# Expert and gate biases added by VectorE out of PSUM instead of one-row matmuls; the output-bias matmul padded to 128 rows

## The diff under test

The expert bias eb2 and the gate bias gb are sent as 128 equal rows within the packed weights. VectorE adds them while it reads PSUM: the logits into a small SBUF tile `glog` ahead of the softmax, and the second expert layer's output into `h2b`, from which ScalarE takes the relu with the gate's weight. The matmul of the output bias contracts over 128 rows: rows 5 to 127 of `topwT` are ones, and those of the bias matrix are zeros. The tensor `rpk` and its DMA are dropped.

```diff
-        topwT = sb("topwT", [NE + 1, P])
+        topwT = sb("topwT", [P, P])
-        out_bias = rpk[:, 0:D]
-        eb2_row, gb_row = rpk[0:1, D:2 * D], rpk[0:1, 2 * D:2 * D + NE]
+        out_bias = w("rows")
+        eb2, gb = w("eb2"), w("gb")
...
         def p_first(pe, m):
-                nc.tensor.matmul(logits, xn2T[:, c, :], gW[:, c, :], start=(c == 0), stop=False)
-            nc.tensor.matmul(logits, onerow[:], gb_row, start=False, stop=True)
+                nc.tensor.matmul(logits, xn2T[:, c, :], gW[:, c, :], start=(c == 0), stop=(c == KD - 1))
...
         def d_gmax(dve, m):
             dve.wait_ge(s1_done, m.n + 1)
-            nc.vector.tensor_reduce(gmax[:, 0:1], logits, AX_X, ALU.max).then_inc(gmax_step, 1)
-            dve.wait_ge(gmax_step, 2 * m.n + 1)
+            wait(dve, gex_ready, m.n)
+            nc.vector.tensor_tensor(glog[:], logits, gb, ALU.add).then_inc(gmax_step, 1)
+            dve.wait_ge(gmax_step, 3 * m.n + 1)
+            nc.vector.tensor_reduce(gmax[:, 0:1], glog[:], AX_X, ALU.max).then_inc(gmax_step, 1)
+            dve.wait_ge(gmax_step, 3 * m.n + 2)
             nc.vector.tensor_scalar(gmax[:, 1:2], gmax[:, 0:1], -1.0, None, ALU.mult).then_inc(gmax_step, 1)
         def a_first(act, m):
-            nc.scalar.activation(gex[:], logits, ACT.Exp, bias=gmax[:, 1:2]).then_inc(gex_ready, 1)
+            nc.scalar.activation(gex[:], glog[:], ACT.Exp, bias=gmax[:, 1:2]).then_inc(gex_ready, 1)
...
         def p_second(pe, m):
             for e in range(NE):
-                o = e2_out[:, e * EH2:(e + 1) * EH2]
-                nc.tensor.matmul(o, e1T[:, e, :], eW2[:, e, :], start=True, stop=False)
-                last = nc.tensor.matmul(o, onerow[:], eb2_row[:, e * EH2:(e + 1) * EH2], start=False, stop=True)
+                last = nc.tensor.matmul(e2_out[:, e * EH2:(e + 1) * EH2], e1T[:, e, :], eW2[:, e, :],
+                                        start=True, stop=True)
...
+        def d_h2b(dve, m):
+            dve.wait_ge(e2_done, m.n + 1)
+            wait(dve, h2_ready, m.n)
+            nc.vector.tensor_tensor(h2b[:], e2_out, eb2, ALU.add).then_inc(h2b_ready, 1)
         def a_h2(act, m):
-            act.wait_ge(e2_done, m.n + 1)
+            act.wait_ge(h2b_ready, m.n + 1)
-                last = nc.scalar.activation(h2[:, s], e2_out[:, s], ACT.Relu, scale=topw[:, e:e + 1])
+                last = nc.scalar.activation(h2[:, s], h2b[:, s], ACT.Relu, scale=topw[:, e:e + 1])
...
         # VectorE's slots
                 if g == 0:
                     node(d_gtop, dve, st, 3)
+                    node(d_h2b, dve, st, 3)
```

More of the change, by code:

```diff
@@ L58, in weight_columns @@
                         ("eW1", KD * NE * EH1), ("eW2", NE * EH2), ("eW3", KD * D), ("gW", KD * NE),
-                        ("b2", D), ("b1", KD), ("sb1", KD), ("sb2", 1), ("eb1", NE), ("eps", 1)):
+                        ("b2", D), ("eb2", NE * EH2), ("gb", NE), ("rows", D), ("b1", KD), ("sb1", KD), ("sb2", 1), ("eb1", NE), ("eps", 1)):
         out[name] = (at, width)
@@ L62, in weight_columns, with build @@
     return out, at
-def build(nc, edges, x, src, dst, weight, base, packed, rows_packed, xn, out):
+def build(nc, edges, x, src, dst, weight, base, packed, xn, out):
     T = x.shape[0] // P
@@ L116, in build @@
         wpk = sb("wpk", [P, WCOLS])
-        rpk = sb("rpk", [NE + 1, 2 * D + NE])
         xt = sb("xt", [P, 2, D])
@@ L138, in build @@
         inv = sb("inv", [P, 1])
+        glog = sb("glog", [P, NE])
         gmax = sb("gmax", [P, 2])
+        h2b = sb("h2b", [P, D])
         gex = sb("gex", [P, NE])
@@ L149, in build @@
         ident = sb("ident", [P, P])
-        onerow = sb("onerow", [1, P])
         zero = sb("zero", [P, 1])
@@ L224, in build @@
         s1_ready, e1_ready, s2_done, e2_done, s2_ready = (sem(s) for s in ("s1_ready", "e1_ready", "s2_done", "e2_done", "s2_ready"))
+        h2b_ready = sem("h2b_ready")
         h2_ready, h2T_done, topwT_done, h2T_ready, topwT_ready = (sem(s) for s in ("h2_ready", "h2T_done", "topwT_done", "h2T_ready", "topwT_ready"))
@@ L530, in d_gmax @@
             dve.wait_ge(s1_done, m.n + 1)
-            nc.vector.tensor_reduce(gmax[:, 0:1], logits, AX_X, ALU.max).then_inc(gmax_step, 1)
-            dve.wait_ge(gmax_step, 2 * m.n + 1)
+            wait(dve, gex_ready, m.n)
[3 more added lines that the diff above has]
+            dve.wait_ge(gmax_step, 3 * m.n + 2)
             nc.vector.tensor_scalar(gmax[:, 1:2], gmax[:, 0:1], -1.0, None, ALU.mult).then_inc(gmax_step, 1)
         def a_first(act, m):
-            act.wait_ge(gmax_step, 2 * m.n + 2)
-            nc.scalar.activation(gex[:], logits, ACT.Exp, bias=gmax[:, 1:2]).then_inc(gex_ready, 1)
+            act.wait_ge(gmax_step, 3 * m.n + 3)
+            nc.scalar.activation(gex[:], glog[:], ACT.Exp, bias=gmax[:, 1:2]).then_inc(gex_ready, 1)
             act.wait_ge(s1_done, m.n + 1)
@@ L759, in _ @@
             sp.dma_start(wpk[:], packed).then_inc(weights_landed, 16)
-            sp.dma_start(rpk[:], rows_packed).then_inc(weights_landed, 16)
             def serve(m, first=False):
@@ L804, in _ @@
             nc.scalar.copy(agg[:, 1:KD, :], zero[:].unsqueeze(2).to_broadcast([P, KD - 1, NPAD])).then_inc(agg_zeroed, 1)
-            act.wait_ge(weights_landed, 32)
+            act.wait_ge(weights_landed, 16)
             def slot(st, g):
@@ L833, in _ @@
             nc.tensor.transpose(p_D[0:1, 0:P], bad[:, 3:4], ident[:]).then_inc(bad_turned, 1)
-            pe.wait_ge(weights_landed, 32)
+            pe.wait_ge(weights_landed, 16)
             def slot(edge_st, edge_g):
@@ L899, in _ @@
             nc.vector.memset(before[:], 0.0)
-            nc.vector.memset(onerow[:], 1.0)
             nc.vector.memset(topwT[:], 1.0).then_inc(dve_const, 1)
             dve.wait_ge(dve_const, 3)
-            dve.wait_ge(weights_landed, 32)
+            dve.wait_ge(weights_landed, 16)
             for e in range(1, NE):
@@ L983, in _ @@
                 all_groups(dve, all_windows)
-                node_work(dve, [d_h, d_xb, d_x2, d_xn2, d_gmax, d_gsoft, d_gtop, d_y],
+                node_work(dve, [d_h, d_xb, d_x2, d_xn2, d_gmax, d_gsoft, d_gtop, d_h2b, d_y],
                           lambda eng: eng.wait_ge(rows_used, ALL_GROUPS))
@@ L1022, in column, with across @@
         return np.asarray(a).reshape(-1, P).T
+    def across(a):
+        return np.broadcast_to(np.asarray(a).reshape(1, -1), (P, np.asarray(a).size))
+    rows = np.concatenate([np.asarray(L0_ffn_eb3), np.asarray(L0_ffn_sb3).reshape(1, -1)])
     eW1 = np.asarray(L0_ffn_eW1)
@@ L1029 @@
         chunks(np.asarray(L0_ffn_eW3).reshape(NE * EH2, D)), chunks(L0_ffn_gW),
-        np.broadcast_to(np.asarray(L0_gnn_b2).reshape(1, D), (P, D)), column(L0_gnn_b1), column(L0_ffn_sb1), column(L0_ffn_sb2), column(L0_ffn_eb1),
+        across(L0_gnn_b2), across(L0_ffn_eb2), across(L0_ffn_gb), padded(rows, P, 0), column(L0_gnn_b1), column(L0_ffn_sb1), column(L0_ffn_sb2), column(L0_ffn_eb1),
         np.broadcast_to(np.asarray(L0_gnn_eps).reshape(1, 1), (P, 1))], axis=1)
-    biases = np.concatenate([np.asarray(a).reshape(1, -1) for a in (L0_ffn_eb2, L0_ffn_gb)], axis=1)
-    rows_packed = np.concatenate([
-        np.concatenate([np.asarray(L0_ffn_eb3), np.asarray(L0_ffn_sb3).reshape(1, -1)]),
-        padded(biases, NE + 1, 0)], axis=1)
     def table(a):
@@ L1041 @@
     arrays = {"x": padded(x, T * P, 0), "src": table(src_t), "dst": table(dst_t), "weight": table(wts_t),
-              "base": base, "packed": packed, "rows_packed": rows_packed}
+              "base": base, "packed": packed}
     arrays = {f"in_{n}": np.ascontiguousarray(a) for n, a in arrays.items()}
```

## The computation

```python
xn = layernorm(x)
agg = segment_sum(edge_weight[:, None] * xn[src], dst, 12500)
h = relu(((1 + eps) * xn + agg) @ w1 + b1)
x = x + h @ w2 + b2
z = layernorm(x)
shared = relu(relu(z @ sW1 + sb1) @ sW2 + sb2) @ sW3 + sb3
# 4 experts, 256 -> 128 -> 64 -> 256
e = relu(z @ eW1 + eb1); e = relu(e @ eW2 + eb2); e = e @ eW3 + eb3
gates = softmax(z @ gW + gb); topv, topi = top_k(gates, 2); topw = softmax(topv)
x = x + shared + sum(e[topi] * topw)
```

## Where the time went without the edit

| what | value |
|---|---|
| median of 3 runs | 2437.63 us (2432.29 to 2444.19) |
| the profiled execution's own time: its span | 2435.4 us |
| TensorE matmul busy | 2315.0 us (95%), 14191 instructions |
| TensorE weight load busy | 2099.9 us (86%) |
| VectorE busy | 1194.1 us (49%) |
| ScalarE busy | 569.3 us (23%) |
| GpSimd busy | 1585.9 us (65%) |
| mean granted TensorE clock | 0.819 of full speed |
| chain of work that ended last | TensorE 94%, ScalarE 2%, VectorE 1%, DMA 1%, issue 1% |

### Its profile

How to read it: one execution, slowest core, us unless ns; L and a number is a source line. 1 busy time by engine, 2 the same in 40 slices (tenths; PEclk the granted TensorE clock), 3 DMA queues, 4 the chain that set the end, 5 groups by cost and what they waited for, 6 DMA issues and landing times.

```text
span 2435.4 us, 50046 instructions
## 1 busy us (share of the span) xinstructions
PE 2315.0 (95%) x14191; PEld 2099.9 (86%) x14191; DVE 1194.1 (49%) x5645; ACT 569.3 (23%) x2088; POOL 1585.9 (65%) x1671
## 2 busy tenths in 40 slices
PE   0299999999999999999999999999999999999998
PEld 0289999898989989989898998999989989898996
DVE  7534554454454545445454454544545445444542
ACT  6402222221222212122222221212212222121222
POOL 0577777777676667666666666676766766666710
PEclk9998988787788888787888887878888888778887
DMA  9543444444343334434343343343433433333310
GB/s 366 195 118 112 125 124 124 118 123 119 109 118 107 109 109 116 115 109 116 106 116 112 107 116 110 114 117 105 120 106 110 116 109 115 112 109 110 115 46 14
DMA packets 126853, 287.22 MB, mean 118 GB/s; under 512 B 31813, under 2 KB 69573, under 8 KB 126698
## 3 DMA queue, kind: packets, MB, share of 16 engines
q0 software_dynamic: 79728, 217.82, 31.4%
q1 hardware_dynamic: 45082, 56.23, 7.1%
q10 hardware_dynamic: 2016, 12.85, 1.3%
HBM read 261.07 MB, written 25.69 MB: 118 GB/s over the span
## 4 chain that ended last, share of the span: by engine, by line
PE 94%; ACT 2%; DVE 1%; issue 1%; DMA 1%; ACTq 0%; DVEq 0%
PE p_agg L396 35%; PE p_C L524 10%; PE p_A L661 8%; PE p_A L459 6%; PE p_E L565 6%; PE p_B L518 6%; PE p_E L564 5%; PE p_A L658 4%; PE p_F L442 4%; PE p_A L656 3%; PE p_E L559 2%; PE p_B L514 2%; ACT agg L341 2%; PE p_B L515 2%; PE p_D L423 1%
## 5 line engine op out<-in xcount | busy, mean ns | idle before, releaser
L275 POOL DMA_INDIRECT rows<-xn,idx x1661 | 1583.7, 953 | 742.9 <-issue 468.4
L396 PEld LDWEIGHTS p_agg<-sel,rows 128*128 128x128 f32 x6644 | 914.0, 221 | 23.6 <-DVE sel L388 6.5
L396 PE MATMUL p_agg<-sel,rows 128*128 128x64 f32 x6644 | 908.1, 302 | 9.1 <-DVE sel L388 5.6
L388 DVE TENSOR_SCALAR sel<-iota_f,relc,wc 128x64 f32<-128x64 f32 x1661 | 404.8, 332 | 33.7 <-issue 18.5
L472 DVE TENSOR_TENSOR agg<-p_A,xt 128x256 f32 (+1 forms) x98 | 41.6, 424 | 670.9 <-PE p_A L459 670.9
L524 PE MATMUL p_C<-xn2T,wpk 128*128 128x128 f32 x1568 | 257.8, 335 | 0.0
L524 PEld LDWEIGHTS p_C<-xn2T,wpk 128*128 128x128 f32 x1568 | 249.7, 250 | 0.0
L661 PE MATMUL p_A<-wpk,h2T 128*128 128x256 f32 x392 | 202.0, 670 | 0.0
L661 PEld LDWEIGHTS p_A<-wpk,h2T 128*128 128x128 f32 x392 | 114.3, 321 | 72.6 <-issue 55.2
L565 PE MATMUL p_E<-rpk,onerow 1*128 1x64 f32 x784 | 170.0, 296 | 0.0
L459 PE MATMUL p_A<-wpk,a1T 128*128 128x256 f32 x392 | 169.2, 581 | 0.0
(11 more groups left out here) (106 smaller groups left out, 2186.9 us busy)
## 6 DMA issues: line engine op xcount, KB each, us to landing
rows<-xn,idx POOLq DMA_INDIRECT x1661
agg<-in_x SPq DMA_DIRECT2D x14, 896.0 KB, 7.8
xn<-agg ACTq DMA_DIRECT2D x14, 896.0 KB, 8.3
xnt<-xn SPq DMA_DIRECT2D x98, 128.0 KB
xt<-in_x SPq DMA_DIRECT2D x98, 128.0 KB
out<-y SPq DMA_DIRECT2D x98, 128.0 KB
wpk<-in_packed SPq DMA_DIRECT2D x1, 2057.0 KB
src_i<-in_src SPq DMA_DIRECT2D x1, 833.0 KB, 11.5
```

What stands on the lines that cost most here:

```text
L275: nc.gpsimd.indirect_dma_start(rows[:, st.par, k, :], None, xn, bass.IndirectOffsetOnAxis(idx[:, st.par, k:k + 1], 0)).then_inc(rows_lande ...
L388: last = nc.vector.tensor_scalar(sel[:, g, k - K0[g], :], iota_f[:], relc[:, k:k + 1], wc[:, k:k + 1], ALU.is_equal, ALU.mult)
L396: last = nc.tensor.matmul(bank_[:, c * WIN:(c + 1) * WIN], rows[:, st.par, K0[g] + k, c * P:(c + 1) * P], sel[:, g, k, :], start=(k == 0), ...
```

## Measured

| | before | after |
|---|---|---|
| median | 2440.91 us (2432.29 to 2455.01, 4 runs) | 2231.23 us (2227.74 to 2232.28, 4 runs) |
| span of the profiled execution | 2435.4 us | 2225.8 us |
| TensorE matmul busy | 2315.0 us | 1873.2 us |
| TensorE idle ahead of the edge matmuls | 9.1 us | 238.8 us |
| mean granted TensorE clock | 0.819 | 0.897 |

The edge matmuls are those of selection matrices and fetched rows (line 396 before, 397 after).

What follows compares the result with a forecast made beforehand. TensorE was taken to bound the kernel: 216 us removed plus 65 us faster expert matmuls gave about 2155 us; up to 200 us from the clock, against a gather floor near 2215, led to 2130 us, range 1970 to 2260.

Steps and rivals of the forecast that it cites:

- TensorE bounds the kernel, and the matmuls that go stand in its chain.: Whole kernel: TensorE matmuls busy 95% of the span; the chain that ended last is 94% TensorE, removed matmuls included.
- 216 us go outright.: TensorE bias matmuls: removing the expert-bias ones saves 170.0 us and the gate-bias ones 45.7 us, 216 us together.
- The expert matmuls between them get faster, 65 us.: Line 564, 784 entries: 161.9 us at 0.18 us an entry becomes 94 us at 0.12, counted as 65 us more.
- The clock may stay up without the one-row matmuls, up to 200 us more.: TensorE clock, mean 0.819: slow stretches often follow one-row matmuls; their absence could save as much as another 200 us.
- The gathers are a floor near 2215 us, if their gaps can't shrink. I expect a part of both: 2130.: Gathers: 1583.7 us busy, 468.4 us between issues, plus prologue and tail; weighed with the clock gain to give 2130 us.
- 115 us of prologue: Kernel start: some 115 us, added with some 50 us after the last gather to reach the 2215 us floor.
- the sum for TensorE alone (2155 us): TensorE: removed bias matmuls and faster expert matmuls together give about 280 us, which is 2155 us.
- VectorE's additions cost nothing.: VectorE, 49% busy: a 256-wide and a 4-wide addition per tile, 60 us in all, a slot ahead of readers; counted nothing.
- The clock falls because full-row matmuls follow more densely: TensorE clock: remaining 2100 us of matmul time stretched by 20%, about 2560 us; chance of slower 0.02.

## Afterwards

### Why the range held and the likeliest time was 100 us too low

**The main cause.** The kernel before was set by TensorE, which needed 23.5 us a tile on average, because its bias matmuls used one row or five rows of the array: they slow the full-row matmuls around them, and the clock is halved for 40% of the time, with a fall 3.3 to 3.7 us after the first one-row matmul of every tile's expert stage. The low clock is what lifted it above the gathers: by an estimate from the kernels with 11 gathers (18.61 us for a tile with the one-row matmuls and no fall, 0.39 us more for the five-row one), a tile at the full clock would take 19.0 us. With the same matmuls padded to 128 rows, none removed and nothing moved to VectorE, the kernel took 2232.1 us, as the change did (2231.2). The new time is set by GpSimd: a gather every 1.25 us, 17 in a tile, is 21.25 us, and TensorE waits for them. With 11 gathers in a tile instead of 17 the changed kernel took 1727.2 us.

**"TensorE bounds the kernel, and the matmuls that go stand in its chain."** Right for the kernel before: TensorE was idle for only 9 us ahead of the edge matmuls, those of selection matrices and fetched rows.

**"216 us go outright."** The number is close to the 210 us measured, and that is chance. The kernel with all bias matmuls kept and padded removed none of that time and gained the same (2232.1 us). Without the cap that the gathers set, the change would have been worth some 700 us, an estimate (2440.9 to 1727.2, the latter with 11 gathers).

**"The expert matmuls between them get faster, 65 us."** (161.9 us less 94 is 68, so the two terms make 284 us and not 280.) The mechanism was right, the size too when nothing else acts: with 11 gathers their line takes 98.3 us busy, against 161.9 before (94 forecast). In the changed kernel itself it takes 138.5 us, as the clock now often falls just ahead of them, behind a wait for a gather. The Trainium skill, "TensorE: Matmul & The Clock Gate", section "LDWEIGHTS (loading the stationary operand)", says that a weight load takes as long for few rows as for 128, the columns alone counting. The trace agrees for the loads: in the kernel before, those of the one-row expert-bias matmuls took 184 ns on average and the 128-row ones between them 191 ns. The pace of load and matmul together is another matter: a one-row matmul between full-row ones takes 0.18 us an entry where a 128-row one in the same place takes 0.11. Why is not shown.

**"The clock may stay up without the one-row matmuls, up to 200 us more."** Right in kind and too small in size: the mean granted clock of 0.819 over 2435.4 us leaves 441 us that a full clock could give back, an estimate. With all 17 gathers the kernel took 2238 us with the five-row matmul as its only short one, and 2249 us with the one-row ones alone. With 11 gathers, the five-row matmul alone cost 39 us and the one-row ones 382, of which 147 through the clock. Both together, in the kernel before, cost more than the sum: 2440.9 less 1727.2 is 714 us, against 421. The difference is the clock. With one-row matmuls the clock falls in nearly every tile (51 falls between 300 and 1500 us before, 50 with the five-row matmul padded and 17 gathers), but with both kinds of short matmul the clock stayed low for 17.1 us in 22 of 50 tiles. The mean tile of 23.5 us lies 4.5 us above the estimated 19.0, which is 440 us in all, in place of 147. Why the low clock lasts longer when both are there isn't settled; the kernel before was not run with 11 gathers. The Trainium skill, same page, Part 1, "What's actually happening", says that the half-speed clock is the default and that activity releases it. The falls behind waits for a gather agree (in the changed kernel TensorE was busy for 0.10 us in the window from 1225 us on and not at all in the next, and the clock was at 1.2 GHz from 1230 us on). Those behind the one-row matmuls came while the profile shows TensorE 100% busy, so the busy share gave no sign of them.

**"The gathers are a floor near 2215 us, if their gaps can't shrink. I expect a part of both: 2130."** This is the step that failed. The floor was right in its total (2215 us against 2231 measured) and then crossed. Its parts were off and made up for each other: 115 us of prologue, where the first gather starts at 82.0 us in both kernels, and 2052 us of gathers and gaps, where they take 2090. The gap of 0.30 us between gathers did not shrink anywhere: before and after, the gathers start 1.25 us apart whenever they don't wait. From the first to the end of the last they take 2090 us (82.0 to 2172.2), and 54 us of work follow, 2226 in all. So 2130 us was not open while the gathers kept this pace, and the sum for TensorE alone (2155 us) lay under this floor too. A floor on another engine is no term to be averaged with the gain; the time is the larger of the two.

**"VectorE's additions cost nothing."** Right while the gathers set the time: 56 us of busy time, and the kernel with all bias matmuls kept and padded, without these additions, is not faster (2232.1 against 2231.2 us).

**"The clock falls because full-row matmuls follow more densely", the way to a slower end.** It did not happen: with 11 gathers TensorE ran through full-row matmuls without a wait, at a clock of 0.999. (Its price also adds up to more: 20% of 2100 us is 420, which on 2155 gives 2575 us and not 2560.)

### What to carry to other kernels

Look for float32 matmuls that contract over a few rows between full ones, and for the granted clock right behind them; padding them with zeros to 128 rows takes a few lines and can be the whole gain. Before summing what a change takes from the engine that sets the time, work out the pace of the next engine per tile (here 17 gathers at 1.25 us) and cap the forecast there. When two changes are measured under such a cap they look alike; lift the cap in an experiment to see what each is worth.

### What the runs showed of the hardware

- A one-row float32 matmul of 64 columns between full-row ones costs 0.18 us an entry, itself and the neighbour alike, at the full clock; padded to 128 rows, 0.11 us.
- The clock fell from 2.4 to 1.2 GHz with TensorE 100% busy, in nearly every tile, 1.7 to 3.7 us after the start of a stretch of 2.5 us with one-row and full-row matmuls in turn; with a single five-row matmul in a tile and 11 gathers it did not fall between 300 and 1500 us (mean 0.998).
- With the one-row matmuls alone a fall cost little (20.3 us for a tile with 3.4 us at 1.2 GHz, against 18.61 us for one without); with a five-row matmul soon behind them the clock stayed at 1.2 GHz for 17.1 us in 22 of 50 tiles, and these took 27.1 us.
- An indirect DMA of 128 rows of 1 KB holds GpSimd for 0.95 us and the next starts 0.30 us later, in every kernel here, whether TensorE was slow or fast.
- The clock falls around TensorE's waits for gathers too: a mean of 0.897 with 17 gathers in a tile, 0.999 with 11, where there are no such waits.
